# Layer norms by Ln and Exp from one activation table, with a reordered opening, third norm and tail, in a two-block attention and FFN kernel

## The edit

- **Inverse deviation.** For every batch of every norm ScalarE computes exp(-0.5 ln(var + eps)) (act_rough: Ln, then Exp after a wait on its own result), and one Newton step follows, on DVE (dve_refine, three small operations after the addition) or on POOL (pool_refine, four after it). Root, reciprocal, bit trick and two of POOL's three Newton steps are gone. One preloaded table set is named for Ln and Exp; the loads of Sqrt and Exp are gone, that of Silu stays, and the set is loaded again after the experts. The pairs stand in ScalarE's program inside the attentions.
- **Opening.** DVE does statistics, Newton step and tiles of batch 0 before the statistics of batch 1. POOL normalises batch 1 after DVE's fourth tile (before: from the first), with a rstd of its own. c32 is loaded in two parts, the first as first load on ScalarE's queue; the part with the masks goes after x2 on SP. The value bias is now a row in c32 that PE adds by four more matmuls, in place of an addition on DVE. The unrounded keys of batch 0 move from DVE to POOL. The warm-up is 6 and 4 matmuls instead of 12.
- **Order in an attention.** On PE batch 1's query product comes after the transposes of batch 0's maxima, in two halves. Batch 0's scores are done as a block before the products for batch 1's maxima, batch 2's transposes stand between them. Batch 3's transposes come before batch 0's output product. KEEP_RAMP is 8 and 8 in attention 1, before the maxima's product and after the scores of batch 0, and none in attention 0 (before: 1 and 4 in both).
- **Norm 2.** DVE normalises batches 0 and 1, POOL adds up batches 2 and 3. The warm-up is 10 instead of 8 matmuls and waits for the first loaded quarter of y instead of batch 0's statistics.
- **Before the router.** Five combined(g) instead of seven ahead of the transposes; two more go to steps 3 and 4 (counted from 0) of the search, in place of six filler matmuls each. Two router products stand before the transposes of batch 3.
- **Tail.** POOL's last bias addition waits for DVE's four centred tiles instead of the residual. Batch 2's last product goes before the transposes of batch 3.

```diff
-WARM0, WARM2 = 12, 8
+WARM0, WARM2 = (6, 4), 10
 KEEP, KEEP_SLOTS, KEEP_ROWS = 6, 18, 12
-KEEP_RAMP = 1, 4
-WHILE_LN = 7
+KEEP_RAMP = 8, 8
+WHILE_LN = 5
 Y_BUFFERS = 4
-SQRT_AT = 5
-RSQRT_MAGIC = float(0x5F3759DF)
+RSQRT_AT = 3
+LN_EXP = "natural_log_exp_and_others"
...
             get_x(0)
             get_x(1)
-            get(c32[:, :], ins["c32"], "c32")
             get(w_att[0][:, :, :], ins["w_att0"], "w_att0")
-            for b in range(2, B):
-                get_x(b)
+            get_x(2)
+            get(c32[:, FIRST_W:C32_W], ins["c32"][:, FIRST_W:C32_W], "c32")
+            get_x(3)
             get(csm[:, :], ins["csm"], "csm")
...
             pe_project_q(pe, L, n, 0)
-            pe_transpose_tokens(pe, n, 1, sum_bank)
             if L.a == 0:
                 pe_project_values(pe, L)
-            pe_project_q(pe, L, n, 1)
+            pe_transpose_tokens(pe, n, 1, sum_bank)
+            if L.a == 1:
+                keep_clock(KEEP_RAMP[0], TX)
             keys_ready(0)
             for i in range(L.hg):
                 pe_max_scores(pe, L, 0, i)
@@ -604,23 +606,36 @@
             pe.wait_ge(load["csm"], 16)
             pe.wait_ge(ident_ready, 1)
             pe.wait_ge(L.v_bd_ready, 1)
-            keep_clock(KEEP_RAMP[0], TX)
             for b in range(B):
                 pe_transpose_maxima(pe, L, n, b)
-                if b + 1 < B:
-                    keys_ready(b + 1)
-                for g in range(L.hg):
-                    if b > 0 or g >= 2:
+                if b == 0:
+                    pe_project_q1(pe, L, n, 0)
+                    for g in range(2):
+                        pe_subtract_maxima(pe, L, 0, g)
+                    pe_project_q1(pe, L, n, 1)
+                    for g in range(2, L.hg):
+                        pe_scores(pe, L, 0, g)
+                        pe_subtract_maxima(pe, L, 0, g)
+                    if L.a == 1:
+                        keep_clock(KEEP_RAMP[1], TX)
+                    pe_transpose_tokens(pe, n, 2, TX)
+                    keys_ready(1)
+                    for g in range(L.hg):
+                        pe_max_scores(pe, L, 1, g)
+                else:
+                    if b + 1 < B:
+                        keys_ready(b + 1)
+                    for g in range(L.hg):
                         pe_scores(pe, L, b, g)
-                    pe_subtract_maxima(pe, L, b, g)
-                    if g == 0 and b >= 1 and few(L, b - 1):
-                        pe_spread(pe, L, b - 1)
-                    if b == 0 and g == 0:
-                        keep_clock(KEEP_RAMP[1], TX)
-                    if b + 1 < B:
-                        pe_max_scores(pe, L, b + 1, g)
+                        pe_subtract_maxima(pe, L, b, g)
+                        if g == 0 and few(L, b - 1):
+                            pe_spread(pe, L, b - 1)
+                        if b + 1 < B:
+                            pe_max_scores(pe, L, b + 1, g)
                 if b == B - 1:
                     break
+                if b == 1:
+                    pe_transpose_tokens(pe, n, 3, TX)
...
-            tokens(0)
+            if L.a == 1:
+                tokens(0)
+                act_rough(act, n, 1)
             tokens(1)
             rounded_q(0)
+            if L.a == 1:
+                act_rough(act, n, 2)
             for b in range(B):
                 rows_m = 2 * L.heads
                 act.wait_ge(L.m_psum, b + 1)
                 nc.scalar.activation(m_t[b % 2][0:rows_m, :], TX[:, :].bitcast(BF16)[0:rows_m, 0:SEQ],
                                      ACT.Copy).then_inc(L.m_t_ready, 1)
+                if L.a == 0 and b == 0:
+                    act_rough(act, n, 2)
+                if 1 <= b < B - 1:
+                    rounded_q(b + 1)
                 for g in range(L.hg):
                     v = L.hg * b + g
                     act.wait_ge(L.scores_ready, v + 1)
@@ -666,17 +689,21 @@
                         act.wait_ge(L.sum_ready, (v - 4) // L.hg + 1)
                     nc.scalar.activation(probs[v % 4][:, :], score_bank[v % 2][:, :], ACT.Exp,
                                          scale=L.scale).then_inc(L.probs_ready, 1)
-                    if v == 0:
+                    if v == 1:
                         rounded_q(1)
                     if g == 0 and b >= 1 and few(L, b - 1):
                         act_spread(act, L, b - 1)
+                if b == 0:
+                    act_rough(act, n, 3)
                 if b + 2 < B:
                     tokens(b + 2)
-                    rounded_q(b + 2)
                 elif b == B - 2:
                     act_tokens(act, n + 1, 0, TX)
+                if 1 <= b < B - 1:
+                    act_rough(act, n + 1, b - 1)
             act_spread(act, L, B - 1)
             act_tokens(act, n + 1, 1, TX)
+            act_rough(act, n + 1, B - 2)
...
             maximum(0)
+            early(2)
             query(1)
-            early(2)
+            early(3)
...
-        def act_deviation(act, n, b, batches=1):
...
-            nc.scalar.activation(ln_s[:, span], moments[:, span, 1], ACT.Sqrt, bias=eps[:, 0:1]).then_inc(deviation_ready, 1)
-
-        def inverse_deviation(dve, chain, n, b, batches=1):
...
+
+        def act_rough(act, n, b):
+
+            span = slice(TPB * b, TPB * (b + 1))
+            act.wait_ge(moments_ready[n], b + 1)
+            nc.scalar.activation(ln_s[:, span], moments[:, span, 1], ACT.Ln, bias=eps[:, 0:1]).then_inc(log_ready, 1)
+            act.wait_ge(log_ready, rough_count(n, b))
+            nc.scalar.activation(rstd[:, span], ln_s[:, span], ACT.Exp, scale=-0.5).then_inc(rough_ready, 1)
+
...
             r, a, v = rstd[:, span], ln_a[:, span], ln_v[:, span]
             dve.wait_ge(moments_ready[n], b + batches)
             chain.step(nc.vector.tensor_scalar(v, moments[:, span, 1], EPS, None, ALU.add))
-            dve.wait_ge(deviation_ready, n + 1)
-            chain.step(nc.vector.reciprocal(r, ln_s[:, span]))
-            chain.settle()
+            dve.wait_ge(rough_ready, rough_count(n, b + batches - 1))
             chain.step(nc.vector.scalar_tensor_tensor(a, r, -0.5, r, ALU.mult, ALU.mult))
...
-        def pool_normalise(pool, chain, x, n, b):
+        def pool_refine(pool, chain, n, b):
...
             pool.wait_ge(moments_ready[n], b + 1)
-            chain.step(ops.tensor_scalar(r.bitcast(I32), v.bitcast(I32), -0.5, RSQRT_MAGIC, ALU.mult, ALU.add))
...
-            for _ in range(3):
...
+            chain.step(ops.tensor_scalar(v, moments[:, span, 1], EPS, -0.5, ALU.add, ALU.mult))
+            pool.wait_ge(rough_ready, rough_count(n, b))
+            chain.step(ops.tensor_tensor(a, r, r, ALU.mult))
+            chain.settle()
+            chain.step(ops.tensor_tensor(a, a, v, ALU.mult))
+            chain.settle()
+            chain.step(ops.tensor_scalar(a, a, 1.5, None, ALU.add))
+            chain.settle()
+            chain.step(ops.tensor_tensor(r, r, a, ALU.mult))
+            chain.settle()
...
-            pool.wait_ge(xn_dve[0], 1)
-            pool_apply(pool, chain, x_in, 0, 1)
-            pool.wait_ge(load["c32"], 16)
+            pool.wait_ge(xn_dve[0], TPB)
+            pool_normalise(pool, chain, x_in, 0, 1)
+            pool.wait_ge(load["c32_first"], 16)
             pool.wait_ge(att[0].k_rot_ready, 1)
+            spread_keys(P_, att[0], 0, k_bd).then_inc(att[0].k_bd_pool, 1)
...
-            pool.wait_ge(xn_dve[2], 1)
-            pool_apply(pool, chain, x_in, 2, 1)
+            pool.wait_ge(xn_dve[2], TPB)
+            for b in range(2, B):
+                span = slice(TPB * b, TPB * (b + 1))
+                pool.wait_ge(y_loaded[b], 16)
+                P_.tensor_tensor(x_in[:, span, :], x_in[:, span, :], x_add[:, span, :], ALU.add).then_inc(sum_pool, 1)
             for b in range(2, B):
...
-            pool.wait_ge(att[1].resid_done, B)
+            pool.wait_ge(xn_dve[3], TPB)
             add_bias(B - 1)
             final(1)
...
+            get(c32[:, 0:FIRST_W], ins["c32"][:, 0:FIRST_W], "c32_first")
...
             act.wait_ge(zeroed, 1)
-            load_table(ACT.Sqrt)
-            act_deviation(act, 0, 0, 2)
-            load_table(ACT.Exp)
-
+            nc.scalar.preload_act_table_set(LN_EXP)
...
                 score_bank[0][:, 0:P].rearrange("p (b k) -> p b k", b=B)[:, :, None, :].to_broadcast([P, B, 4, KV]),
                 ACT.Copy).then_inc(att[0].ctx_t_ready, 1)
+            act_tokens(act, 0, 0, TX)
+            act_rough(act, 0, 1)
...
-            load_table(ACT.Sqrt)
             for g in range(WHILE_LN):
-                if g == SQRT_AT:
-                    act_deviation(act, 1, B - 1)
-                    load_table(ACT.Exp)
+                if g == RSQRT_AT:
+                    act_rough(act, 1, B - 1)
                 combined(g)
...
-            load_table(ACT.Sqrt)
-            act_deviation(act, 2, 0, 2)
-            load_table(ACT.Exp)
```

(29 more changed lines are left out.)

133 lines of the change are left out of this document (59 added, 74 removed).

## What the kernel has to compute

```
x = x + cross_attention_16_heads(layernorm(x), ctx)   # q, k with bias and rotation, softmax, value bias, output bias
x = x + routed_ffn(layernorm(x))                      # 8 experts, each takes its top 256 of 2048 tokens, silu between two products
x = x + cross_attention_8_heads(layernorm(x), ctx)    # rotation, no biases
x = x + grouped_ffn(layernorm(x))                     # 8 groups of 256 tokens, two linear layers with biases, nothing between them

layernorm(x) = (x - mean(x)) / sqrt(var(x) + 1e-5)    # over the 128 features
```

## Baseline

| | us |
|---|---|
| median of 3 runs | 249.84 |
| lowest, highest | 249.10, 250.43 |
| the profiled execution | 248.61 |
| its span, first to last instruction | 246.8 |
| PE busy | 179.5 (73%) |
| DVE busy | 153.4 (62%) |
| POOL busy | 120.1 (49%) |
| ScalarE busy | 65.5 (27%) |

### Profiler output for the unedited kernel

How to read it: one execution, slowest core, us unless ns; L and a number is a source line. 1 busy time by engine, 2 the same in 40 slices (tenths; PEclk the granted TensorE clock), 3 DMA queues, 4 the chain that set the end, 5 groups by cost and what they waited for, 6 DMA issues and landing times.

```text
span 246.8 us, 3290 instructions
## 1 busy us (share of the span) xinstructions
PE 179.5 (73%) x1162; PEld 113.7 (46%) x1170; DVE 153.4 (62%) x373; ACT 65.5 (27%) x128; POOL 120.1 (49%) x227
## 2 busy tenths in 40 slices
PE   5497789899988578586677996300067878899954
PEld 5262334454685464244336985300062434564644
DVE  1899889899462887897700210124496296766674
ACT  2411324244256002000004443300020133343350
POOL 3358688354471380000077777885015508085780
PEclk9769799999999968979889999955555599999995
DMA  6999999510102100000022211399600000000013
GB/s 177 384 405 429 417 371 323 180 42 3 44 3 85 11 4 0 0 3 0 0 47 56 56 44 54 37 228 316 161 37 0 1 1 3 0 0 3 0 42 127
DMA packets 19551, 25.25 MB, mean 102 GB/s; under 512 B 3920, under 2 KB 15568, under 8 KB 18768
## 3 DMA queue, kind: packets, MB, share of 16 engines
q1 hardware_dynamic: 17184, 22.30, 25.7%
q0 software_dynamic: 1920, 2.16, 4.9%
q10 hardware_dynamic: 432, 0.59, 0.7%
HBM read 17.65 MB, written 7.41 MB: 102 GB/s over the span
## 4 chain that ended last, share of the span: by engine, by line
PE 38%; issue 19%; DVE 16%; POOL 13%; DMA 8%; ACT 4%; another core or an unknown queue 0%; SPq 0%; DVEq 0%; POOLq 0%; ACTq 0%
POOL y L910 8%; PE bank L504 7%; PE bank L472 6%; PE bank L565 4%; PE bank L574 3%; PE bank L1259 3%; POOL w L897 3%; PE bank L483 2%; PE bank L443 2%; DMA y<-xn_t,slot_token 2%; DMA x_in<-in_x 2%; DVE xn L803 2%; DVE stats L774 2%; ACT xn_t L643 2%; PE bank L527 2%
## 5 line engine op out<-in xcount | busy, mean ns | idle before, releaser
L897 POOL DMA_INDIRECT w<-dispatch_rows,slot_token x16 | 15.5, 969 | 36.6 <-DVE slot_token L1186 32.0
L1245 PE MATMUL bank<-zero 128*128 128x128 f32 x40 | 8.2, 393 | 27.2 <-DVE moments L777 24.4
L504 PE MATMUL bank<-q_t,k_bd 128*128 128x512 f32 x48 | 25.0, 609 | 0.1
L910 POOL DMA_INDIRECT y<-xn_t,slot_token x16 | 22.1, 1379 | 4.9 <-issue 4.3
L472 PE MATMUL bank<-xn_t,w_att 128*128 128x512 f32 x32 | 20.9, 786 | 4.1 <-ACT xn_t L643 4.1
L1192 DVE TENSOR_SCALAR xn_t<-bank,w 128x128 f32<-128x128 f32 x16 | 4.9, 346 | 29.0 <-PE bank L1381 29.0
L1245 PEld LDWEIGHTS bank<-zero 128*128 128x128 f32 x40 | 7.8, 300 | 27.4 <-issue 24.5
L581 PE MATMUL bank<-csm 128*128 128x512 f16 x64 | 18.9, 442 | 2.0 <-ACT m_t L660 2.0
L708 DVE TENSOR_REDUCE m_max<-bank 128x16 f32<-128x512 f32 x24 | 15.3, 682 | 6.3 <-PE bank L483 6.3
L667 ACT ACTIVATE probs<-bank 128x512 f32<-128x512 f32 x24 | 14.4, 598 | 16.3 <-PE bank L511 13.3
L812 POOL TENSOR_SCALAR ln_v<-moments 128x4 f32<-128x4 f32 x9 | 2.0, 221 | 32.4 <-DVE moments L777 32.3
(11 more groups left out here) (155 smaller groups left out, 414.3 us busy)
## 6 DMA issues: line engine op xcount, KB each, us to landing
y<-zero SPq DMA_DIRECT2D x4, 1024.0 KB, 17.7
w2t<-in_w2t SPq DMA_DIRECT2D x1, 2048.0 KB, 12.9
w<-in_w SPq DMA_DIRECT2D x1, 2048.0 KB, 17.4
w_down<-in_w_down SPq DMA_DIRECT2D x1, 1536.0 KB, 23.1
x_in<-in_x SPq DMA_DIRECT2D x4, 256.0 KB, 6.6
dispatch_rows<-xn SPq DMA_DIRECT2D x4, 256.0 KB, 2.4
x_in<-y SPq DMA_DIRECT2D x1, 1024.0 KB, 5.5
xn<-y SPq DMA_DIRECT2D x1, 1024.0 KB, 5.3
```

The lines of the kernel that those rows point to most:

```text
L504: nc.tensor.matmul(score_bank[v % 2][:, :], k_bd[:, b, g * P:(g + 1) * P], q_t[b % 2][:, :], start=True, stop=False)
L897: P_.indirect_dma_start(rows[:, c, :], None, dispatch, bass.IndirectOffsetOnAxis(ap=slot_token[:, c:c + 1].bitcast(U32), axis=0)).then_inc ...
L910: P_.indirect_dma_start(y[e % Y_BUFFERS], bass.IndirectOffsetOnAxis(ap=slot_token[:, c:c + 1].bitcast(U32), axis=0), expert_out[:, e, h, : ...
L1245: nc.tensor.matmul(TX[:, 0:P], zero[:, :], zero[:, :], start=True, stop=True)
```

## A guess before measuring

Bound: the chain of PE, DVE and their hand-offs through both attentions, with POOL and DMA only in the experts. Terms 4.5 + 1.0 + 1.7 + 3.3 + 1.5 = 12.0 us, against the median 249.84 giving 237.8; own range 235 to 240.5.

## Measured

The edit saved 3.0% of the run time.

The changed kernel takes 240.75 us (median of 4 runs, 239.64 to 242.9), the kernel before 249.56 (4 runs, 249.1 to 250.43): ratio 0.9698, 95% interval 0.9652 to 0.9743. In a second session it took 241.05 (4 runs) against 250.13 (7 runs), ratio 0.9646 (0.9539 to 0.9754). Medians here are of all runs; the ratios leave out a run that lies over 1.5% above the fastest of its kernel, two of those seven for example. Forecast were 237.8 us, a range of its own of 235 to 240.5, and 234.5 to 243.5 with the two faster rivals: the result lies 0.25 us outside the first and inside the second.

What follows compares the result with a forecast made beforehand.

Steps and rivals of the forecast that it cites:

- the two faster rivals: Clock stays low (239.9 us, chance 0.2), or first attention loses the opening's gain (241.8 us, chance 0.13).
- Opening: First norm to batch 0's value products: batch 0 goes alone, m_hl comes earlier; 4.5 us, bounds 2.5 to 5.5.
- Inside the batches: Both attentions: output product fills PE's wait for batch 3's copy, half expected in the first; 1.0 us, bounds 0 to 1.4.
- Before the router: Two of seven combined(g) move into the router's search, so the logits copy starts earlier; 1.7 us, bounds 0.9 to 1.8.
- Third norm: Third norm to value products: shorter norm, batch 1 on DVE; 3.9 us at full clock, 2.2 at half; term 3.3, bounds 1.5 to 4.3.
- Tail: After the last statistics: centring without POOL beside it, batch 2's product before batch 3's transposes; 1.5 us, bounds 0.7 to 1.9.
- Table loads: ScalarE: eight loads of 1.28 us become few; counted at nothing in the sum.
- Experts: Middle of the kernel: gathers and indirect adds belong to POOL and DMA, and the change leaves them alone; no term.
- A sign that the prediction named: Before the router: logits copied about 7 us earlier, all gains so far together, if the prediction is right.
- the low clock: Rival: PE's clock stays low, both norms at their half-clock values; 9.9 us gained, or 239.9 us; chance 0.2.
- the loss of the opening's gain in the first attention: Rival: DVE is all but full there; opening keeps 1.5 us, batches 0; 8.0 us gained, 241.8 us; chance 0.13.
- The slower one: Rival: Ln and Exp share no table, 2.6 us a pair; five pairs on the path give 13 us; chance 0.04.

Runs made afterwards that it cites:

- e5: The kernel before once more, nothing edited, for a second profile: 249.62 us.
- e1: The changed kernel once more, nothing edited, for a second profile: 241.05 us.
- e10: Changed kernel with the opening's order undone: VectorE makes the moments of batches 0 and 1 before it refines and normalises batch 0; 241.06 us.
- e4: Changed kernel with TensorE transposing batches 2 and 3 before all four router products, as in the kernel before: 239.71 us.
- e8: Changed kernel without the products of zeros ahead of the third norm and in the second attention's first pauses: 242.31 us.
- e11: Changed kernel with ScalarE made to leave and reload the Ln and Exp table ahead of 12 of 16 pairs: 266.67 us, ratio 1.0734.
- e6: Changed kernel with GpSimd's output sum of batch 1 right after batch 0's, and batch 3's bias addition waiting for VectorE's first output tile: 240.71 us.

## Afterwards

### Why the prediction was right, and where it was not

The direction and the wide range were right; the forecast's own range was missed by 0.25 us. The sum was 12.0 us and the stages give 8.6 (e5 to e1, 247.8 to 239.2, in which search and experts cancel). By its steps:

- **Opening, 4.5 (2.5 to 5.5).** 4.2 against e5, 4.9 against the first profile; where the clock falls 1.7 and 2.5, at or below the lower bound. Value products were forecast near 31; they are at 30.25 to 30.93 in eight profiles. The steps hold: tiles at 9.3, from q_tr to m_hl 3.6 us, m_hl at 20.84, between the 19.9 and 21.35 forecast, and the way from there as long as before (9.88 and 9.78). That "batch 0 alone" is a small part of it (0.2 us at q_tr, e10) the prediction did not say; no run takes the other parts of the opening (loads, value product, keys, POOL's release) one by one.
- **Inside the batches, 1.0.** Attention 1 gains 1.0, attention 0 loses 0.3: the failed step is the half that was expected in the attention where VectorE is full. 0.7 in all. No run shows what costs attention 0 its 0.3.
- **Before the router, 1.7 (0.9 to 1.8).** 0.8. Batch 3's tiles came when forecast, 5.41 us behind the last output product (75.2 is 5.56 behind). The mis-sized step: the two router products ahead of its transposes were counted at nothing. TensorE turned to them 0.6 us after the last tile, and a copy and two more products still followed; e4 gets 0.85 us back, together 1.7.
- **Third norm, 3.3 (1.5 to 4.3).** 2.4 against e5, 5.1 against the first profile. The mis-sized term is the base: the row it started from, was an execution at half clock, 2.7 us slower than e5's. The new side came out shorter than forecast, m_hl 13.9 us after the stage's start (14.5 at full clock) and 8.55 on to the value product (9.2). The split into 3.9 at full and 2.2 at half clock took the query product to be on the path; e8 shows that it isn't. Of the 2.4 us, the part that the clock holds in e5's execution (0.66 and 0.68) stays open.
- **Tail, 1.5 (0.7 to 1.9).** 0.6 to 0.8. The centring takes 0.87 (1.1 forecast), but the step "Newton 239.75" counted 0.8 us where it took 2.6 (233.77 to 236.36): POOL's additions, no longer beside the centring, moved beside the next small instructions, and stretched two of the four. The sum also started from 244.0, where the earlier trace rows give 244.27 for the end of the last output. The Trainium skill (SBUF — State Buffer, the notes on the shared port pair) says that the loser of the pair "fully blocks" until the other's instruction is over; the rows agree to a few hundredths, POOL ends at 235.12 and 236.33, the two Newton instructions at 235.14 and 236.36. The prediction used the rule for the third norm, where it cost 0.85 us (line 824), and not here, where it decided.
- **Table loads, nothing.** Right: three in the whole kernel, none inside the attentions. The Trainium skill (ScalarE: Activation LUTs, What ACT_TABLE_LOAD costs) adds a drain to each load; the loads of e11 show none, with 0.2 and 0.1 us of idle time ahead of twelve each, all together, and the next activation 0.01 us behind a load.
- **Experts, "left alone".** Right, but the base was not: the profiled execution of before had experts 2 to 5 us faster than any other profile and a third norm 2.7 slower. The two pull against each other, so its 248.61 lay only 1.2 us below the median while two of its stages were off by more.

A sign that the prediction named did not come: the logits copy was to be about 7 us earlier and is 4.7 (78.08 in e5, 73.43 in e1).

Of the rivals, the low clock came in part (opening, some executions), at 1.0 to 2.5 us and not throughout; the loss of the opening's gain in the first attention came to 0.3 us. That the time, 240.75, lies near the 239.9 to 241.8 of these two is no sign for either: five terms, each short by 0.3 to 1 us, brought it there. The slower one said that five pairs on the path decide. By the mean price it is 12.0 / 2.1, six pairs; by the profile of e11 the three ahead of the first value product come to 11.6 us, nearly all of it.

### What to carry to other kernels

When an operation is taken off from beside another engine's, look what it lands beside next: POOL's additions cost the centring 1.75 us before, the Newton step 2.0 after, the centring 0.7 again in e6. Compare stages, not spans, and take a second profile of both kernels before a stage's row carries a term: two stages of the one profile of before were off by 4.1 and 2.7 us. Put the transposes of the last batch ahead of products that can wait, when its input is all but there (e4).
